# Gate and experts in one pipelined stage, with an extra 512-column product per pair on TensorE

### What is the reference?

```python
def _layernorm(x, axis=-1, eps=1e-05):
    m = jnp.mean(x, axis=axis, keepdims=True)
    v = jnp.var(x, axis=axis, keepdims=True)
    return (x - m) / jnp.sqrt(v + eps)

def _L0_ffn_ref(x, Wg, bg, We, be):            # 16 experts, 128x128 each
    scores = jax.nn.softmax(jnp.mean(x, axis=1) @ Wg + bg, axis=-1)
    idx = jnp.argmax(scores, axis=-1)
    gate = jnp.take_along_axis(scores, idx[:, None], axis=-1)
    W_sel = We[idx]
    b_sel = be[idx]
    y = jnp.einsum('bsd,bdo->bso', x, W_sel) + b_sel[:, None, :]
    return gate[:, :, None] * y
...
h = h + _L0_ffn_ref(_layernorm(h, axis=-1), Wg, bg, We, be)
```

### Which lines change?

The gate stage and the expert stage become one. Each step p normalises pair p+1 once (ScalarE, all four tiles, straight from `H`), transposes pair p and copies it out into one of 16 slots of `zT`, with the sum over the tokens taken in that copy. Every 8 pairs the 16 images' logits, experts and gates are worked out and sent through DRAM, and the expert products of a pair follow 14 steps after its transposes. In each of the 78 steps TensorE also makes one product of 512 columns into banks 6 and 7, which nobody reads. Memory of the slice block is laid under the new slots, and the splitting of the expert biases moves into the stage. Cut to its core:

```diff
 # VectorE
-            def renorm(p, b):
-                dve.wait_ge(exp_normedT, START + p - 1)
-                for t in range(2):
-                    last = nc.vector.tensor_scalar(zz[:, b, t, :], H[:, ds(p * 4 + t, 1), :]...,
-                                                   mvall[:, ds(p * 4 + t, 1)], rall[:, ds(p * 4 + t, 1)],
-                                                   ALU.subtract, ALU.mult)
+            def gate_step(p, i, r, out_ok, front_ok, gates_ok):
+                if out_ok:
+                    gated(p - LAG, i - LAG, i % 2, ...)
+                if gates_ok and i % RUN == 1:
+                    choose(r)
+                if gates_ok and i % RUN == 2:
+                    gate_of(r)
+                if front_ok(3):
+                    gate_meanvar_of(p + 3, (i + 1) % 2)
+                if front_ok(2):
+                    gate_shift_of(p + 2, i % 2)
+                if front_ok(3):
+                    gate_eps_of(p + 3, (i + 1) % 2)
+                if front_ok(4):
+                    gate_stats_of(p + 4, i % 2)
 # ScalarE
+            def gate_norm(p, b):
+                act.wait_ge(gate_shift, START + p + 1)
+                act.wait_ge(exp_normedT, START + p - 1)
+                for t in range(4):
+                    last = nc.scalar.activation(zz[:, b, t, :], H[:, ds(p * 4 + t, 1), :]...,
+                                                ACT.Identity, bias=gshift[:, b, t:t + 1], scale=rstd[:, b, t:t + 1])
+                last.then_inc(exp_normed, 1)
+            def turned(p, i):
                 act.wait_ge(exp_normedT, START + p + 1)
-                act.wait_ge(exp_out, START + p - 1)
-                nc.scalar.activation(zT[:, b, :], bank(b, 128, W2), ACT.Identity).then_inc(exp_normedT_in, 1)
+                act.wait_ge(exp_out, START + p - (SLOTS - 1))
+                for k in range(2):
+                    last = nc.scalar.activation(zT[:, i % SLOTS, k * NT:(k + 1) * NT], ps[:, i % 2, k * NT:(k + 1) * NT],
+                                                ACT.Identity, accum_out=sums[...])
+                last.then_inc(exp_normedT_in, 1)
 # TensorE
-            with pe.Fori(0, NPAIR // 2) as r:
-                for b in (0, 1):
-                    p = 2 * r + b
-                    pe.wait_ge(gate_normed, START + p + 1)
-                    for i in range(2):
-                        for t in range(2):
-                            last = nc.tensor.matmul(ps[:, 0, ds(p * 2 + i, 1)], x1e[:, b, 2 * i + t, 0:DIM], onec[:, :],
-                                                    start=(t == 0), stop=(t == 1))
-                    last.then_inc(gate_sums, 1)
+            def keep_busy(b):
+                nc.tensor.matmul(bank(6 + b, 128, 512), ident[:, :], we[:, 0:4, :].rearrange("p e n -> p (e n)"),
+                                 start=True, stop=True)
+            def gate_step(p, i, r, turn_ok, out_ok, gates_ok):
+                if out_ok and (i - LAG) % RUN == 0:
+                    pe.wait_ge(g_in, ...)
+                if turn_ok:
+                    turn(p, i % 2)
+                if gates_ok and i % RUN == 0:
+                    logits(r, (i // RUN - 1) % 2)
+                if out_ok:
+                    ...
+                    expert(p - LAG, i - LAG, i % 2)
+                keep_busy(i % 2)
```

More of the change, by code:

```diff
@@ L34, in vit_slice_moe @@
     PARTS0 = START - 40
+    OUT0 = 16
     ctx = ExitStack()
@@ L100, in vit_slice_moe, with lb @@
         bnorm = sb("bnorm", [TT, 2, DIM])
+        slicing = ExitStack()
+        def lb(name, shape, dt=f32):
+            return slicing.enter_context(nc.sbuf_tensor(name, shape, dt))
         wx = sb("wx", [SD, SH, DIM])
@@ L121, in vit_slice_moe @@
         grec = sb("grec", [TT, 4 * SH])
-        wT = sb("wT", [128, 2, 2, W2])
-        Tp = sb("Tp", [128, 4, DIM + 1])
         seps = sb("seps", [128, 4])
         srec = sb("srec", [128, 4])
[L126 to L131, removed]
         rmx = sb("rmx", [128, 4])
@@ L135, in vit_slice_moe @@
         arec = sb("arec", [128, 4])
-        ET = sb("ET", [128, 512])
-        Gs = sb("Gs", [128, 4, DIM])
         NE = D["be"].shape[0]
@@ L141, in vit_slice_moe @@
         wg = sb("wg", [128, NE])
-        bg = sb("bg", [IMGS, NE])
+        bg = sb("bg", [16, NE])
         bias2 = Lw[0:2, :, :, :].rearrange("p b t n -> p (b t n)").rearrange("p (e n) -> p e n", e=NE)
@@ L147, in vit_slice_moe @@
         onec = sb("onec", [TT, 1])
[L148 to L159, removed]
-        zz = x1e[:, :, :, 0:DIM]
-        mrall = sb("mrall", [TT, 2 * IMGS])
-        zT = sb("zT", [128, 2, W2])
+        GI = 16
+        gshift = sb("gshift", [TT, 2, 4])
+        spare4 = sb("spare4", [1, 2])
+        spare5 = sb("spare5", [1, 2])
+        sums = sb("sums", [128, 2, GI])
+        lg = sb("lg", [GI, NE])
+        top = sb("top", [GI, 8])
+        topi = sb("topi", [GI, 8], mybir.dt.uint32)
+        ntop = sb("ntop", [GI, 1])
+        lge = sb("lge", [GI, NE])
+        lsum = sb("lsum", [GI, 1])
+        gate = sb("gate", [GI, 1])
+        gateb = sb("gateb", [128, 2 * GI])
+        idxrow = sb("idxrow", [1, 2 * GI], mybir.dt.uint32)
+        zz = x1e[:, :, :, 0:DIM]
+        wT = lb("wT", [128, 2, 2, W2])
+        Tp = lb("Tp", [128, 4, DIM + 1])
+        TpT = lb("TpT", [128, 512])
+        tok = lb("tok", [128, 4, SD])
+        tokT = lb("tokT", [SD, 512])
+        AT = lb("AT", [SD, 512])
+        Us = lb("Us", [128, 4, DIM])
+        Sm = lb("Sm", [128, 4, 128])
+        ET = lb("ET", [128, 512])
+        Gs = lb("Gs", [128, 4, DIM])
+        slicing.close()
+        SLOTS, LAG, RUN = 16, 14, 8
+        zT = sb("zT", [128, SLOTS, W2])
         parts_d = nc.dram_tensor("parts_d", [2, 128, 4, W2], f32).ap()
-        gate_d = nc.dram_tensor("gate_d", [1, IMGS], f32).ap()
-        idx_d = nc.dram_tensor("idx_d", [1, IMGS], mybir.dt.uint32).ap()
+        gate_d = nc.dram_tensor("gate_d", [2, GI], f32).ap()
+        idx_d = nc.dram_tensor("idx_d", [2, GI], mybir.dt.uint32).ap()
         ps = ctx.enter_context(nc.psum_tensor("ps", [128, 8, 512], f32))
@@ L293, in vit_slice_moe @@
         gate_rstd = counter("gate_rstd")
[L294 to L297, removed]
+        gate_shift = counter("gate_shift")
         exp_normed = counter("exp_normed")
-        exp_normed_act = counter("exp_normed_act")
         exp_normedT = counter("exp_normedT")
@@ L303, in vit_slice_moe @@
         exp_added = counter("exp_added")
+        gate_logits = counter("gate_logits")
+        gate_logits_in = counter("gate_logits_in")
+        gate_top = counter("gate_top")
+        gate_chosen = counter("gate_chosen")
+        gate_summed = counter("gate_summed")
+        gate_made = counter("gate_made")
         w_in = sem("w_in")
@@ L307, in vit_slice_moe @@
         w_pl = sem("w_pl")
-        g_pe = sem("g_pe")
-        g_dv = sem("g_dv")
-        g_act = sem("g_act")
         g_out = sem("g_out")
-        g_in = sem("g_in")
+        g_in = counter("g_in")
         bias_in = sem("bias_in")
@@ L423, in _ @@
                 (wg[:, :], D["wg"]),
-                (bg[:, :], D["bg_row"].to_broadcast([IMGS, NE])),
+                (bg[:, :], D["bg_row"].to_broadcast([16, NE])),
             ]
@@ L431, in _, with gates_out, gates_back @@
             sp.dma_start(bias2, D["be"].unsqueeze(0).to_broadcast([2, NE, DIM])).then_inc(bias_in, 16)
[L433 to L438, removed]
-            EVEN = 96
-            RUN = 8
+            EVEN = 96
+            def gates_out(r, half):
+                sp.wait_ge(gate_chosen, START + r + 1)
+                sp.wait_ge(gate_made, START + r + 1)
+                sp.dma_start(gate_d[half:half + 1, :].rearrange("a n -> n a"), gate[:, :]).then_inc(g_out, 16)
+                sp.dma_start(idx_d[half:half + 1, :].rearrange("a n -> n a"), topi[:, 0:1]).then_inc(g_out, 16)
+            def gates_back(r, half):
+                sp.wait_ge(g_out, OUT0 + 32 * r + 32)
+                sp.dma_start(gateb[:, half * GI:(half + 1) * GI], gate_d[half:half + 1, :].to_broadcast([128, GI])).then_inc(g_in, 16)
+                sp.dma_start(idxrow[:, half * GI:(half + 1) * GI], idx_d[half:half + 1, :]).then_inc(g_in, 16)
             def store(p):
@@ L457, in store_rest, with gate_step @@
                     sp.dma_start(dst[at:at + 1], hh[row:row + 1, :, 1, :]).then_inc(rest_out, 16)
[L458 to L461, removed]
+            def gate_step(p, i, r, stored, gated):
+                if stored:
+                    store(p - LAG)
+                if gated and i % RUN == 2:
+                    gates_out(r, (i // RUN - 1) % 2)
+                if gated and i % RUN == 3:
+                    gates_back(r, (i // RUN - 1) % 2)
+                if stored and (i - LAG) % RUN == RUN - 1:
+                    store_rest(p - LAG - (RUN - 1))
+            for p in range(SLOTS):
+                gate_step(p, p, p // RUN - 1, p >= LAG, p >= RUN)
+            with sp.Fori(1, NPAIR // SLOTS - 1) as it:
```

(208 more changed lines are left out.)

### What did one profiled run look like?

How to read it: one execution, slowest core, us unless ns; L and a number is a source line. 1 busy time by engine, 2 the same in 40 slices (tenths; PEclk the granted TensorE clock), 3 DMA queues, 4 the chain that set the end, 5 groups by cost and what they waited for, 6 DMA issues and landing times.

```text
span 7024.3 us, 209837 instructions
## 1 busy us (share of the span) xinstructions
PE 6493.5 (92%) x61738; PEld 5234.2 (75%) x61739; DVE 5600.3 (80%) x18137; ACT 4444.2 (63%) x8934; POOL 2415.7 (34%) x2127
## 2 busy tenths in 40 slices
PE   8899999998999999899999989999999059999779
PEld 8877777776777777677777767777777048888667
DVE  1388888787888888788888778888888878888643
ACT  2277777666777775577777657777766025555433
POOL 0122222263222216422222452222236754444530
PEclk9899999999999999999999989999999579999755
DMA  7744444204444430244444014444420000000002
GB/s 252 222 130 129 129 130 131 67 0 115 130 130 130 130 108 2 71 130 131 130 128 130 26 30 130 129 129 129 131 65 0 13 0 0 0 0 0 1 21 53
DMA packets 559857, 616.60 MB, mean 88 GB/s; under 512 B 84705, under 2 KB 509889, under 8 KB 559745
## 3 DMA queue, kind: packets, MB, share of 16 engines
q1 hardware_dynamic: 559746, 615.27, 30.7%
HBM read 394.28 MB, written 220.60 MB: 88 GB/s over the span
## 4 chain that ended last, share of the span: by engine, by line
PE 86%; DVE 4%; ACT 4%; issue 3%; POOL 1%; DMA 1%; DVEq 0%; SPq 0%; ACTq 0%; POOLq 0%
PE ps L1421 13%; PE ps L1396 13%; PE ps L1436 12%; PE ps L1573 5%; PE ps L1329 4%; PE ps L1462 3%; PE ps L1582 3%; PE ps L1477 3%; PE ps L1368 3%; PE ps L1361 3%; PE ps L1363 3%; PE ps L1797 2%; ACT U L1211 2%; PE ps L1720 2%; PE ps L1625 2%
## 5 line engine op out<-in xcount | busy, mean ns | idle before, releaser
L1136 ACT ACTIVATE U<-ps 99x396 f32<-99x396 f32 x4096 | 1996.7, 501 | 743.4 <-PE ps L1421 693.5
L701 DVE TENSOR_REDUCE mx<-ps 99x2 f32<-99x394 f32 x4096 | 2206.8, 563 | 237.9 <-PE ps L1396 207.4
L483 POOL TENSOR_TENSOR rstd<-ve,half 99x4 f32<-99x4 f32 x704 | 721.9, 1025 | 3418.7 <-DVE ve L672 2761.0
L1396 PE MATMUL ps<-QK 96*99 96x198 f32 x8192 | 1574.9, 284 | 12.7 <-DMA QK<-parts_d 8.6
L1421 PE MATMUL ps<-QK 112*99 112x198 f32 x8192 | 1573.3, 284 | 5.5 <-ACT QK L1126 3.7
L1396 PEld LDWEIGHTS ps<-QK 96*99 96x99 f32 x8192 | 1057.6, 167 | 336.9 <-issue 210.5
L1421 PEld LDWEIGHTS ps<-QK 112*99 112x99 f32 x8192 | 1040.3, 166 | 286.4 <-issue 125.5
L1436 PE MATMUL ps<-U 99*32 99x198 f32 (+1 forms) x16384 | 954.1, 338 | 0.5
L1436 PEld LDWEIGHTS ps<-U 99*32 99x32 f32 (+1 forms) x16384 | 390.9, 109 | 217.0 <-ACT U L1136 2.0
L1582 PE MATMUL ps<-w,U 128*99 128x128 f32 x4096 | 489.4, 273 | 0.0
L1573 PE MATMUL ps<-yT,w 128*128 128x396 f32 x1024 | 403.8, 518 | 58.3 <-ACT yT L1203 58.3
(11 more groups left out here) (177 smaller groups left out, 11436.0 us busy)
## 6 DMA issues: line engine op xcount, KB each, us to landing
parts_d<-parts SPq DMA_DIRECT2D x256, 792.0 KB, 3.3
QK<-parts_d SPq DMA_DIRECT2D x1536, 99.0 KB, 2.2
QK<-parts_d SPq DMA_DIRECT2D x3072, 49.5 KB, 2.1
U<-in_patches SPq DMA_DIRECT2D x128, 588.0 KB, 4.5
out_h<-H SPq DMA_DIRECT2D x128, 96.0 KB, 1.7
w<-in_fc_w SPq DMA_DIRECT2D x8, 128.0 KB
wqkv<-in_qkv_w SPq DMA_DIRECT2D x4, 192.0 KB
wc<-in_conv_w SPq DMA_DIRECT2D x1, 384.0 KB
```

The costliest lines, as they stand in the source:

```text
L483: nc.gpsimd.tensor_tensor(rstd[:, b, :], ve[:, b, :], half[:, :], ALU.pow).then_inc(s_pw, 1)
L701: nc.vector.reduce_max(mx[:, qt, 2 * t:2 * t + 2], bank(S_BANK + u % 2, TT, W2).rearrange("p (e m) -> p e m", e=2)[:, :, 0:VT], AX.X).then ...
L1136: nc.scalar.activation(PT[:, v, :], bank(T_BANK + v % 2, TT, W2), ACT.Exp, scale=SCALE).then_inc(probs_ready, 1)
L1396: last = nc.tensor.matmul(ps[0:TT, S_BANK + u % 2, e * NT:(e + 1) * NT], QK[0:96, b, t, 0, jj * NT + qt * TT:jj * NT + (qt + 1) * TT], QK[ ...
```

### How long did it take before?

| what | value |
|---|---|
| median of three runs | 7024.15 us (7022.03 to 7025.29) |
| the profiled execution's own time | 7026.1 us |
| its span | 7024.3 us |
| PE busy | 6493.5 us (92%) |
| PEld busy | 5234.2 us (75%) |
| DVE busy | 5600.3 us (80%) |
| ACT busy | 4444.2 us (63%) |
| POOL busy | 2415.7 us (34%) |
| mean granted TensorE clock | 0.935 |

### Faster or slower?

New time over old: 0.9745, so faster.

The changed kernel takes 6844.4 us (median of four runs, 6842.57 to 6845.76) against 7023.55 us before (median of four as well): 179 us less, ratio 0.9745 with a 95% interval of 0.9728 to 0.9762. The forecast was 6842 us, range 6800 to 6940.

What follows compares the result with a forecast made beforehand. Full steps were taken as bound by TensorE at the full clock, 3.2 us each; 10 us of start, 41, 160, 38 and 8 us summed to 257 us, the end at 6842 us, range 6800 to 6940.

Steps and rivals of the forecast that it cites:

- The expert stage is bound by TensorE at the low clock: Old kernel's second stage: TensorE sets the time, 3.79 us a pair, PE busy throughout, granted clock 0.50.
- The unread product brings the clock back (7 in 10): Fused stage: the extra 512-column product a step restores the full clock, chance 7 in 10; it then takes about 1.0 us.
- If the clock stays low, the end is at 6998: Fused stage with the extra product at the low clock: a full step about 5.6 us, sum 413 us, still earlier.
- Start and first 14 steps, 51 us: Opening of the fused stage: 10 us of start and bias splitting, then 14 steps of 2.9 us without experts (41).
- 50 full steps of 3.2 us, bound by TensorE, 160 us: Middle of the fused stage at full clock: 2.2 us of expert work a pair plus 1.0 for the extra product.
- ScalarE needs 2.7 us a step, VectorE about the same: Fused stage: ScalarE's four normalisations, 2 x 0.87, and a two-part copy, about 0.9, make 2.7 us; VectorE assumed similar.
- Last 14 steps of 2.7 us, 38, and 8 us for the last store: End of the fused stage: 14 steps without transposes at 2.7 us each (38), then 8 us for the final store.

### Why was the prediction right, and where a step missed?

The main cause: fusing the stages takes out the first pass over the pairs and the pause behind it, 145 of the 179 us. With the unread product left out of the fused stage, the kernel took 6882.8 us against 7028.0 before. The trace of the kernel before shows the pause and the first expert product:

```profile
6773.76 1.55 PE L1786 MATMUL ps<-ident,x1e 99*128 99x99 f32 x8 [14.12 <-DVE x1e L1062]
...
6776.47 0.53 PE L1794 MATMUL ps<-wo,ones 2*99 x1 [1.16 <-ACT zT L1309]
```

From the last slice add (6584.9) to that product are 191.5 us, and from there to the end 247.8. Fused and without the unread product, the same two parts took 43.4 and 252.1 us. The rest, some 34 us, is TensorE's clock, which the unread product raises: the changed kernel's ratio to before is 0.9745, without the product 0.9795, and the intervals (to 0.9762, from 0.9779) do not meet. The split depends on the order: the product alone, in the old expert stage, gave 45 us.

- *The expert stage is bound by TensorE at the low clock.* Right. The old kernel took 3.79 us a pair at a granted clock of 0.50. With only the product added to that stage, TensorE did more work in each pair and a pair still fell to 3.02 us at 1.00, 6983.1 us in all.
- *The unread product brings the clock back (7 in 10).* Right. Without it the fused stage stood at 0.50 from its first expert product to its end, though PE showed 185 us busy of 195 in the full steps. With it the clock was 0.96 on average over the full steps. The Trainium skill, "TensorE: Matmul & The Clock Gate", section "What's actually happening", says that "the default state is throttled, and activity releases the throttle". The traces agree: 0.50 without the product, and 1.00 over 180 us when it was added to the old expert stage. The reason that the prediction gave for the old stage's low clock, short products with gaps, is not what the profile shows: PE is marked busy for 100 us of 100 there, and for 180 of 180 with the product added. What in the longer product raises the clock stays open.
- *If the clock stays low, the end is at 6998.* That was the sum for a product that is there and does not help, and no run showed that case. The low clock without the product gave 6882.8 us.
- *Start and first 14 steps, 51 us.* Measured 43 (6584.06 to the first expert product at 6627.46).
- *50 full steps of 3.2 us, bound by TensorE, 160 us.* This step missed, in the bound more than in the size. TensorE needs 2.99 us, not 3.2 (0.87 for the unread product, put at 1.0, and 2.12 for the rest, put at 2.2), and does not set the step: 24 steps took 80 us, 3.33 each, and they took the same 80 us when the product was halved. What set it was a ring: VectorE's addition of the gated result waits for the expert products; the shift (minus mean over standard deviation) of a pair to come stands behind it in VectorE's list; ScalarE waits for the shift, and TensorE for ScalarE's normalised tiles, behind which it loads the expert numbers before the next products. With the gated addition moved to the end of VectorE's step, steps took 2.99 us and the kernel 6832.7 us. Two steps at the low clock, of 5.49 and about 5.3 us, come on top, and a shorter fall of the clock (0.57 from 6702 to 6706); the full steps took 174 us.
- *ScalarE needs 2.7 us a step, VectorE about the same.* Too much: 55.5 and 54.3 us busy in 24 steps, 2.3 each. That both lie under TensorE's 2.99 is why the wait, and not any engine's work, was the bound.
- *Last 14 steps of 2.7 us, 38, and 8 us for the last store.* Measured 38 (6801.4 to 6839.1) and 5.

The sum, 257 us forecast and 260 measured, came out so close by luck: the full steps took 14 us more than forecast, the start and the last store 8 and 3 us less.

### What carries over to other kernels?

Where a stage shows a granted clock of 0.50 with TensorE as its bound, a product that nobody reads can pay for itself: here 0.87 us a step took TensorE's other work from 3.8 to 2.1 us. Price the fusion and the clock apart, since the larger part here, 145 of 179 us, was the removed pass. And when a step is longer than any engine's work in it, look for the wait that stands ahead of other engines' work in some engine's list: moving one addition behind the statistics gave 12 us more.

### What did the runs show of the hardware?

- PE marked busy and the granted clock are different things. The old expert stage showed PE busy for 100 us of 100 at 0.50 (6900 to 7000); the same stage with one longer product a pair showed 180 of 180 at 1.00.
- In the old stage the clock rose after a single product of 512 columns: begun at 6785.94 at the low clock, and by 6789.40 the bias product had gone from 0.53 to 0.35 us. In the changed kernel's full steps it took two: the products at 6630.44 and 6635.94 ran at the low clock, and the transposes at 6637.63 took 0.51 us where those at 6632.15 had taken 0.87.
- With a product of 256 columns the clock did not settle: 0.61, 1.00 and 0.51 in three stretches of one stage, and the kernel gained 165 us over before where it gained 179 with 512 columns. The cheaper filler was the dearer one in these runs.
